# A decoder block on one core: where the tiles that TensorE reads begin in the partition

### Which function is being tuned?

```python
def reference(x, ctx_1024, L0_attn_Wqkv, L0_attn_Wout, w_q, w_k, w_v, w_o, W_fc, ln_w, ln_b, W_proj):
    # x, ctx: (16, 128, 256) f32; layernorm over 256 without weights
    x = x + attn(layernorm(x), Wqkv, Wout)        # 8 heads of 64, rope, window of 64, causal, softmax
    x = x + xattn(layernorm(x), ctx, ctx, w_q, w_k, w_v, w_o)   # 16 heads of 64, causal, softmax
    x = x + ffn(layernorm(x), W_fc, ln_w, ln_b, W_proj)
    return x

def ffn(x, W_fc, ln_w, ln_b, W_proj):             # hidden size 1024
    h = einsum('btd,hd->bth', x, absmean(W_fc))   # absmean: sign(W/g) * min(round(|W/g|), 1), g = mean|W| + 1e-6
    h = gelu(h)
    h = layernorm(h, ln_w, ln_b)
    return einsum('bth,dh->btd', h, absmean(W_proj))
```

### What was edited?

The sizes, the instructions and their order stay as they are; only the addresses of tiles change. The small tiles of statistics are put first, the counter is then rounded up to a multiple of 2048, and the rest follows. `region(64)` ahead of the weights puts these 64 bytes off; `hTh`, `hTl`, `bh` and `bl`, which share the weights' region, begin 64 bytes before it. By the sizes, the tiles begin at these places modulo 128 (before: counted from the first tile's place; after: absolute):

| tile | before | after |
|---|---|---|
| `xn`, `xh`, `xl` | 0 | 0 |
| `craw`, `ch`, `cl`, `q_t`, `k_t`, `ropec`, `vA`, `vB` | 32 | 0 |
| `oh`, `ol`, `prob`, `probT`, `fh`, `fl`, `g` | 96 | 0 |
| `fn` | 32 | 0 |
| `hTh`, `hTl`, `bh`, `bl` | 64 | 0 |
| weights `w1h`, `w1l`, `woh`, `wol`, `w2`, `wfc`, `wpj` | 64 | 64 |
| `ident` | 0 | 0 |

The diff, without the part that moves the four small tiles of `Norm` into a class `Small`:

```diff
@@ -196,37 +206,13 @@
             return ctx.enter_context(nc.semaphore(name))
 
 
-        x_sb = sb("x_sb", [P, B, D])
-        r_const = region(3 * P * 4)
-        const = sb("const", [P, 3, P], at=r_const)
-        cos_t, sin_t, ident = const[:, 0, :], const[:, 1, :], const[:, 2, :]
-        mask_w = sb("mask_w", [P, TH, P], BF16)
-        mask_c = sb("mask_c", [P, TH, P], BF16)
-        cs_q = sb("cs_q", [P, 2, P])
-        ones_t = sb("ones_t", [P, P])
-        lnw_bc = sb("lnw_bc", [P, F])
+        mx = sb("mx", [P, 4, TH])
+        sm = sb("sm", [P, 4, TH])
+        rc = sb("rc", [P, 4, TH])
         lnb_col = sb("lnb_col", [P, FC])
-        cb = sb("cb", [P, D], at=r_const)
         scratch = sb("scratch", [P, 1])
         neghalf = sb("neghalf", [P, NB])
         warm = sb("warm", [P, 1])
-        norm_x = Norm(sb, "x", sb("xn", [P, NB, D]), sb("xh", [P, DC, GT], F32R), sb("xl", [P, DC, GT], F32R))
-
-        mx = sb("mx", [P, 4, TH])
-        sm = sb("sm", [P, 4, TH])
-        rc = sb("rc", [P, 4, TH])
-        r_prob = region(4 * TH * P * 4)
-        mask_raw = sb("mask_raw", [P, 2, P], at=r_prob)
-        prob = sb("prob", [P, 4, TH * P], at=r_prob)
-        probT = sb("probT", [P, 2, TH * P])
-        oh = sb("oh", [P, NB, H2 // 2, P], F32R)
-        ol = sb("ol", [P, NB, H2 // 2, P], F32R)
-        r_stage = region(4096)
-        stage = sb("stage", [P, F], at=r_stage)
-
-        r_g = region(F * 4)
-        ropes = sb("ropes", [P, 2, 2, GT], at=r_g)
-        g = [sb("g0", [P, F], at=r_g), sb("g1", [P, F])]
         gstats = sb("gstats", [P, NB, 2, 6])
         gmv = sb("gmv", [P, NB, 2])
         gvareps = sb("gvareps", [P, NB])
@@ -235,7 +221,39 @@
         gam = sb("gam", [P, 2])
         thr = sb("thr", [P, 2])
         nthr = sb("nthr", [P, 2])
-
+        small_x, small_f = Small(sb, "x"), Small(sb, "f")
+
+
+        nxt[0] += (-nxt[0]) % 2048
+        x_sb = sb("x_sb", [P, B, D])
+        r_const = region(3 * P * 4)
+        const = sb("const", [P, 3, P], at=r_const)
+        cos_t, sin_t, ident = const[:, 0, :], const[:, 1, :], const[:, 2, :]
+        cb = sb("cb", [P, D], at=r_const)
+        ones_t = sb("ones_t", [P, P])
+        mask_w = sb("mask_w", [P, TH, P], BF16)
+        mask_c = sb("mask_c", [P, TH, P], BF16)
+        norm_x = Norm(small_x, sb("xn", [P, NB, D]), sb("xh", [P, DC, GT], F32R), sb("xl", [P, DC, GT], F32R))
+        r_m = region(8192)
+        craw = sb("craw", [P, DC, GT], at=r_m)
+        ch = sb("ch", [P, DC, GT], F32R, at=r_m + 2048)
+        cl = sb("cl", [P, DC, GT], F32R, at=r_m + 4096)
+        r_stage = region(4096)
+        stage = sb("stage", [P, F], at=r_stage)
+        norm_f = Norm(small_f, sb("fn", [P, NB, D], at=r_m + 6144), sb("fh", [P, DC, GT], F32R, at=r_stage),
+                      sb("fl", [P, DC, GT], F32R, at=r_stage + 2048))
+        lnw_bc = sb("lnw_bc", [P, F])
+
+        r_prob = region(4 * TH * P * 4)
+        mask_raw = sb("mask_raw", [P, 2, P], at=r_prob)
+        prob = sb("prob", [P, 4, TH * P], at=r_prob)
+        probT = sb("probT", [P, 2, TH * P])
+        oh = sb("oh", [P, NB, H2 // 2, P], F32R)
+        ol = sb("ol", [P, NB, H2 // 2, P], F32R)
+
+        r_g = region(F * 4)
+        ropes = sb("ropes", [P, 2, 2, GT], at=r_g)
+        g = [sb("g0", [P, F], at=r_g), sb("g1", [P, F])]
 
         r_q = region(H2 // 2 * GT * 4)
         q_t = sb("q_t", [P, H2 // 2, GT], at=r_q)
@@ -245,28 +263,24 @@
         r_v = region(8192)
         vA = sb("vA", [P, NB, I1], at=r_v + 4096)
         vB = sb("vB", [P, NB, I2], at=r_v)
-        r_m = region(8192)
-        craw = sb("craw", [P, DC, GT], at=r_m)
-        ch = sb("ch", [P, DC, GT], F32R, at=r_m + 2048)
-        cl = sb("cl", [P, DC, GT], F32R, at=r_m + 4096)
-        norm_f = Norm(sb, "f", sb("fn", [P, NB, D], at=r_m + 6144), sb("fh", [P, DC, GT], F32R, at=r_stage),
-                      sb("fl", [P, DC, GT], F32R, at=r_stage + 2048))
+        region(64)
         r_1 = region(32768)
         w1h = sb("w1h", [P, DC, 3 * I1], F32R, at=r_1)
         w1l = sb("w1l", [P, DC, 3 * I1], F32R, at=r_1 + 12288)
         woh = sb("woh", [P, I1 // P, D], F32R, at=r_1 + 24576)
         wol = sb("wol", [P, I1 // P, D], F32R, at=r_1 + 28672)
         fraw = sb("fraw", [P, 2, DC * F], at=r_1)
-        hTh = sb("hTh", [P, NB, FC, P], F32R, at=r_1)
-        hTl = sb("hTl", [P, NB, FC, P], F32R, at=r_1 + 8192)
-        bh = sb("bh", [P, FC, P], F32R, at=r_1)
-        bl = sb("bl", [P, FC, P], F32R, at=r_1 + 4096)
+        hTh = sb("hTh", [P, NB, FC, P], F32R, at=r_1 - 64)
+        hTl = sb("hTl", [P, NB, FC, P], F32R, at=r_1 + 8128)
+        bh = sb("bh", [P, FC, P], F32R, at=r_1 - 64)
+        bl = sb("bl", [P, FC, P], F32R, at=r_1 + 4032)
         wfc = sb("wfc", [P, DC, F], F32R, at=r_1 + 16384)
         wpj = sb("wpj", [P, FC, D], F32R, at=r_1 + 24576)
         r_2 = region(65536)
         w1raw = sb("w1raw", [P, DC, 3 * I1], at=r_2)
         woraw = sb("woraw", [P, I1 // P, D], at=r_2 + 12288)
         w2 = sb("w2", [P, 2, WP, F], F32R, at=r_2)
+        cs_q = sb("cs_q", [P, 2, P])
         assert nxt[0] <= nc.sbuf_usable_end, nxt[0]
 
 
```

More of the change, by code:

```diff
@@ L44, with __init__ @@
 GAMMA_EPS = 1e-6
[L47 to L53, removed]
+class Small:
+    def __init__(self, sb, tag):
         self.stats = sb(tag + "_stats", [P, NB, 6])
@@ L57, in __init__ @@
         self.rstd = sb(tag + "_rstd", [P, NB])
+class Norm:
+    def __init__(self, small, xn, xh, xl):
+        self.xn = xn
+        self.xh = xh
+        self.xl = xl
+        self.stats = small.stats
+        self.mv = small.mv
+        self.vareps = small.vareps
+        self.rstd = small.rstd
 class Phase:
```

### Where does the old version spend its time?

The page is one execution under the profiler, slowest core; times in us unless marked ns, Lnnn a source line. Parts: engine busy times, 40 slices in busy tenths (PEclk is TensorE's granted clock), DMA queues, the critical chain, the costliest instruction groups (busy, mean ns, idle before and its releaser), DMA issues.

```text
span 595.4 us, 13574 instructions
## 1 busy us (share of the span) xinstructions
PE 538.0 (90%) x4818; PEld 478.0 (80%) x4818; DVE 384.8 (65%) x813; ACT 370.7 (62%) x1155; POOL 247.7 (42%) x245
## 2 busy tenths in 40 slices
PE   3679999999989857989999999999999999999775
PEld 3568878888879746878988988989988988998664
DVE  4787779777952555586386486487478477358455
ACT  3167566756665583389397397477668758748641
POOL 0765667566741330044243343335325424413520
PEclk9899999999989878999999999999999999999999
DMA  8201001100100400000000000000002000000001
GB/s 292 84 36 38 11 24 35 35 31 6 54 2 1 160 18 2 1 19 2 1 19 2 1 2 19 1 0 18 0 0 88 0 0 18 0 2 19 1 1 36
DMA packets 10854, 16.04 MB, mean 27 GB/s; under 512 B 704, under 2 KB 8640, under 8 KB 10816
## 3 DMA queue, kind: packets, MB, share of 16 engines
q1 hardware_dynamic: 10816, 15.54, 7.7%
HBM read 13.44 MB, written 2.10 MB: 26 GB/s over the span
## 4 chain that ended last, share of the span: by engine, by line
PE 66%; ACT 11%; DVE 10%; issue 7%; POOL 4%; DMA 1%; DVEq 0%; SPq 0%; ACTq 0%; POOLq 0%
PE ps_p L362 10%; PE ps_p L363 9%; PE ps_p L364 9%; ACT prob L737 8%; PE ps_o L407 7%; PE ps_t L397 5%; PE ps_s L501 3%; PE ps_s L447 3%; DVE prob L1001 2%; PE ps_x L362 2%; PE ps_p L520 2%; PE ps_x L537 2%; PE ps_p L521 2%; POOL prob L1296 2%; PE ps_x L363 2%
## 5 line engine op out<-in xcount | busy, mean ns | idle before, releaser
L1296 POOL TENSOR_TENSOR prob<-prob,rc 128x512 f32<-128x512 f32 x96 | 100.6, 1048 | 190.9 <-DVE rc L1014 190.9
L737 ACT ACTIVATE prob<-prob,mx 128x128 f32<-128x128 f32 x384 | 149.0, 391 | 49.1 <-DVE mx L1005 48.8
L737 ACT ACTIVATION_READ_ACCUMULATOR prob<-prob,mx 128x1 f32 x384 | 72.5, 189 | 0.0
L397 PE MATMUL ps_t<-const,prob 128*128 128x128 f32 x384 | 56.8, 281 | 12.9 <-POOL prob L1296 10.2
L1005 DVE TENSOR_REDUCE mx<-prob 128x4 f32<-128x512 f32 x96 | 65.3, 681 | 1.8
L725 ACT ACTIVATE probT<-ps_t 128x512 f32<-128x512 f32 x96 | 53.6, 595 | 18.3 <-PE ps_t L397 18.2
L397 PEld LDWEIGHTS ps_t<-const,prob 128*128 128x128 f32 x384 | 43.0, 142 | 22.4 <-POOL prob L1296 16.1
L725 ACT ACTIVATE oh<-ps_o 128x512 fp32r<-128x512 f32 x48 | 28.4, 592 | 47.9 <-PE ps_o L407 47.9
L1303 POOL TENSOR_TENSOR ropec<-ropec,ropes 128x256 f32<-128x256 f32 x64 | 47.3, 765 | 24.5 <-DVE ropes L1035 24.5
L1018 DVE TENSOR_TENSOR ol<-ps_o,oh 128x512 fp32r<-128x512 f32 x48 | 32.9, 686 | 25.0 <-ACT oh L725 25.0
L362 PE MATMUL ps_x<-w,oh 128*128 128x256 f32 x128 | 38.4, 300 | 8.0 <-DVE ol L1018 4.6
(11 more groups left out here) (157 smaller groups left out, 1708.7 us busy)
## 6 DMA issues: line engine op xcount, KB each, us to landing
stage<-wx SPq DMA_DIRECT2D x8, 512.0 KB, 3.2
craw<-ctxT SPq DMA_DIRECT2D x8, 256.0 KB, 2.5
out<-x_sb SPq DMA_DIRECT2D x8, 256.0 KB, 2.1
x_sb<-x SPq DMA_DIRECT2D x1, 1792.0 KB, 12.3
w1raw<-wqkv SPq DMA_DIRECT2D x3, 512.0 KB, 6.3
fraw<-wfcT SPq DMA_DIRECT2D x1, 1024.0 KB, 4.8
fraw<-wprojT SPq DMA_DIRECT2D x1, 1024.0 KB, 7.4
woraw<-wout SPq DMA_DIRECT2D x1, 512.0 KB, 8.1
```

What stands on the lines that cost most here:

```text
L397: last = nc.tensor.transpose(ph.t_bank(ps_t, t)[:, h * P:(h + 1) * P], prob[:, t % 4, h * P:(h + 1) * P], ident)
L737: last = nc.scalar.activation(p, p, ACT.Exp, bias=mx[:, t % 4, h:h + 1], accum_out=sm[:, t % 4, h:h + 1])
L1296: tt(p, p, bcast(rc[:, t % 4, :], P), ALU.mult).then_inc(ph.normed, 1)
```

### How fast was the old version?

| | |
|---|---|
| median of 3 runs | 598.52 us (597.51 to 600.31) |
| profiled execution | 597.27 us, span 595.4 us |
| PE (matmul) | 538.0 us busy, 90% of the span, 4818 instructions |
| PEld (weight load) | 478.0 us, 80%, 4818 |
| DVE | 384.8 us, 65% |
| ACT | 370.7 us, 62% |
| POOL | 247.7 us, 42% |
| chain that ended last | PE 66%, ACT 11%, DVE 10%, issue 7%, POOL 4%, DMA 1% |
| granted PE clock, mean | 0.973 |

### What was expected?

TensorE, busy for 90% of the span, was taken to set the time where the change acts; terms of 2.7, 2.9 and 1.8 us made 7.4 us, counted as 6.5 for waits on softmax, giving 592.0 us, range 587 to 598.

### Faster or slower?

New time over old: 0.9963, so close to no change.

The kernel takes 596.83 us (median of 13 executions, 594.93 to 598.80) beside 598.68 us for the kernel before on the same chip (13 executions). The ratio is 0.9963 with a 95% interval of 0.9946 to 0.998: faster by 0.37%, about 1.2 to 3.2 us. The forecast was 6.5 us less than before; the time lies inside its range of 587 to 598 us.

A forecast was written before the change was run, and what follows sets the result against it.

The forecast's parts named there:

- The term for `ch`: 384 matmuls of `ch`, starting every 120 ns before, save 7 ns each: 2.7 us.
- The term for `oh`: 576 matmuls of `oh`, with both kinds of output weights, save 5 ns each: 2.9 us.
- The term for `hTh`: 256 matmuls of `hTh`, starting every 120 ns before, save 7 ns each: 1.8 us.
- The feared cost: Equal operand places slow 1280 score and probability products by 5 ns, 6.4 us, giving about 605 us; slower: chance 0.06.

### Why the forecast of 592 us was too low

**The mechanism held in part: the distance between the places of the held and the streamed operand decides which paces a 128x256 product can take, but it does not by itself set the pace.** A matmul holds one operand, brought in by a weight load of its own (4818 loads on PEld for 4818 matmuls), and streams the other: weights are held and activations streamed for `xh` (the normalized input) and `ch` (the context), activations are held and weights streamed for `oh` (the attention's output) and `hTh` (the hidden layer). The forecast read a start every 113 ns for operands at 0 and 64 modulo 128 bytes, and 118 to 120 ns for other pairs. With both operands of every product at one place all groups of 128x256 products went to about 120 ns and the kernel to 600.05 us, 0.36% over the kernel before, where the change with its 64 bytes between the places is 0.37% under it. With the two places exchanged `xh`, `ch` and `hTh` kept their paces, `oh` stayed near its slow one, and the kernel took 596.56 us. Of blocks of six distances at the full clock, none of `ch`, `oh` or `hTh` in the kernel before (places 32, 32 and 0 apart), and none of any group at equal places, went near 113.3 ns. Wherever 113.3 ns was seen the weights lie, by the tiles' sizes, 64 bytes past the activations modulo 256 as well as modulo 128, so the runs do not tell the two periods apart. The Trainium skill, page "TensorE: Matmul & The Clock Gate", section "Part 2: What happens when you issue a matmul", says that TensorE reads the two operands through two independent ports and that loading the next weights takes no read bandwidth from the running matmul. The runs do not bear out an independence of the two reads: the products of `ch` go at 120.0 ns with the operands at one place, and at a mean of 114.5 with 64 bytes between them. Where the two operands get in each other's way is not shown.

**The step that failed is that every product at 0 against 64 would go at 113 ns.** That pace was read from one stretch of `xh`. At this distance there are two paces, 113.3 and 117.8 ns, and the kernel before already had both in `xh`, whose mean there was 115.7. After the change, of blocks of six distances in the second pass, 35 of 49 of `ch` were nearest the fast pace, but 6 of 43 of `oh` and, in the steps, 2 of 24 of `hTh`. The means went from 119.9 to 114.5 ns for `ch`, from 118.2 to 117.1 for `oh` and from 119.5 to 117.4 for `hTh` (to 114.4 at the end of the kernel). The term for `ch`, 2.7 us, came to 384 x 5.4 ns = 2.1 us. The term for `oh`, 2.9 us for 576 products, came to 384 x 1.1 ns = 0.4 us in the second pass. The term for `hTh`, 1.8 us, came to 192 x 2.1 ns in the steps and 64 x 5.1 ns at the end, about 0.7 us. An uncounted gain of 0.07 us in each step, about 0.6 us in all, came from 512-column products that hold `ch`; with all operands at one place it came as well (230.5 ns from start to start, 229.9 after, 233.8 before), so the 64 bytes are not what they need. By the forecast's terms a step of the second pass loses 0.80 us (48 x 7 ns, 48 x 5 and 32 x 7); it lost 0.40 us, from 46.64 to 46.24. From its first score product on, the second pass gave 3.9 us in the profiled executions, where the terms add up to 7.4 us and the forecast counts 6.5. This is the main cause of the small gain: the change does speed the products up, but most stretches that hold activations (`oh`, `hTh`) went at 117.8 ns, within about 2 ns of their old pace.

**The first pass gives nothing to the end.** Its share of the forecast, about 1.0 us (192 products with the output weights of the self-attention, 5 ns each), was no gain at all: four of its steps took 78.5 us before and after, although PE worked 0.3 us less in them. PE is busy for 75 of these 78.5 us and still does not set the pace. With both operands of every product at one place PE had 1.0 us more to do than in the kernel after and the four steps took 0.1 us more, while the waits ahead of the probability transposes shrank from 2.9 to 2.3 us.

**The clock took some of the rest.** In the profiled executions the second pass to the end took 3.9 us less (398.35 to 394.43 us from its first score product on), but that product started 1.8 us later (198.89 us instead of 197.10). The two rows of windows below, before and then after, have the granted PE clock third from the end.

```profile
0.00:50.00 50.00, 32.02 (x296) 27.54 (x300) 31.90 (x63) 20.55 (x52) 23.91 (x31) 0.93 0.36 123
```

```profile
0.00:50.00 50.00, 31.89 (x236) 28.22 (x237) 30.45 (x61) 18.02 (x48) 23.32 (x31) 0.86 0.35 123
```

PE is busy for only 32 of these 50 us, and the clock was at its lower level, 1.2 GHz, for 6.8 us before and twice 6.8 us after. The first step of the first pass, in which the added stretch lies, took 23.4 us where it was 21.3. The mean clock was 0.971 in 13 executions after, 0.973 in 25 before; over 68 executions of five kernels, compared within each kernel, a microsecond of full clock lost goes with 0.45 us more time, by which this is about 0.6 us. The exact share stays open: moving `ch` alone cut a step by 0.19 us and left the time at 598.22 beside 598.21 us, with a mean clock of 0.967.

**The feared cost did not come.** The forecast's strongest way to a slower kernel was that the score and probability products, whose operands now lie at equal places, slow down. They take 4.17 and 4.10 us of a step of the second pass, before and after, to 0.01 us. For the scores there was nothing to fear: `q_t` and `k_t` lay at equal places before too. The probability products did go from 64 bytes apart to 0, and 128 columns show nothing of what 256 show.

**What stays open** is why nearly all stretches that hold activations and stream weights run at the slower pace in the steps of the second pass. The tiles are not the reason: at the end of the kernel after, successive stretches of `hTh` went at 113.5, 118 and 113.6 ns, and with one product of 16 columns ahead of each, in one execution, they all went at 118. For `ch` the runs show what settles it: in the five kernels in which `ch` lies 64 bytes from its weights, each of its 35 stretches in the second pass, entered from `xh` without a gap, went on at the pace of the `xh` before it, 113.3 or 117.8 ns. The stretches of `oh` and `hTh` are entered from products of other shapes, and what gives them their pace is not shown. No kernel here made most stretches of `oh` and, in the steps, of `hTh` enter the faster pace.

### What carries over to other kernels?

Where matmuls with a weight load each follow one another without gaps, look at the distance between their starts, not at their durations, and compare stretches of one shape: here 113, 118 and 120 ns told of operand places that the busy times, 538.0 and 534.5 us of PE, barely showed. For 128x256 products put the two operands 64 bytes apart (0 apart gave 120 ns, 32 apart 118 to 120; 512 columns were as fast at 0 as at 64, and 128 columns showed no difference), but take the mean over all stretches that already lie so as the pace to expect, not that of the best one. Count a faster matmul only in stages whose steps get shorter with it: a stage can have PE busy 96% of the time and be paced by another chain.

### What did the runs show of the hardware that was not expected?

At the full clock, 2.4 GHz, no 128x256 stretch went under 113.3 ns, and a stretch of 48 products of `ch` can hold 113.3 or 117.8 ns with the same instructions and addresses. At the lower clock nothing of this shows: `oh` went at 213.7 ns in the kernel before, 213.4 after and 213.3 with all operands at one place. The timeline of the kernel after, at 1.2 GHz:

```profile
562.28 0.41 PE L378 MATMUL ps_x<-w,ol 128*128 128x256 f32 x1
...
564.42 0.41 PE L376 MATMUL ps_x<-w,oh 128*128 128x256 f32 x1
```

Ten distances in 2.14 us make 214 ns, and 256 columns at 1.2 GHz take 213.3; half of that, 106.7 ns, is what no stretch at 2.4 GHz came down to. The Trainium skill, page "TensorE: Matmul & The Clock Gate", section "Wait — 56ns, not 53.3ns?", gives the columns divided by 1.2 GHz for the lower level, which the trace bears out, and the columns divided by 2.4 GHz and about 2.5 ns for the higher one. By that, as an estimate, 256 columns at the higher level would take 109.2 ns, which no stretch here reached.
